# Seven block products in place of eight for five relations of a graph layer, with the low parts of x kept in 16 bits

### Which function is being tuned?

```python
xn = _layernorm(x)                      # x: 1250 x 1024, float32
# _L0_gnn_ref, 8 relations, 20000 edges
out = xn @ root + bias
for r in range(8):                      # weight[r]: 1024 x 1024
    mask = (edge_type == r)
    sums = segment_sum(xn[src] * mask[:, None], dst, num_segments=n)
    cnt = segment_sum(mask, dst, num_segments=n)
    out = out + (sums / maximum(cnt, 1.0)[:, None]) @ weight[r]
z = concatenate([out, xn]) @ w_gate + b_gate
gnn = tanh(out) * z + xn * (1.0 - z)
mix = ...   # linear attention with a Taylor feature map, 8 heads of 16
x = x + gnn + mix
x = x + ffn(_layernorm(x))              # FP4-rounded gate, up and down products
```

### What was edited?

Relations 0 to 4 (FAST = 5) leave the steps. For each, x is seen as 5 pairs of tiles (tile t and tile t + 5) and two halves of its 1024 columns, W as four 512 x 512 blocks, and seven products of block sums are formed with the additions of Strassen's scheme in Winograd's form. Four sums of x (high part float32r, low part float16) are made while x is normalized; the four sums of W are made on VectorE, stored in memory and loaded again as weights ("units": 128 rows of a block of W or of a sum, 140 in all, in a ring of 5; the low parts of even units are made on VectorE, of odd ones on GpSimd). The work is cut in 350 groups of 6 matmuls. The low parts of x are kept as float16 and ScalarE widens 256 columns of them for each group; x is scaled by 4096 and the copies out of PSUM scale back. The full low parts go to memory in the start and come back, with a part of the high ones, before the remaining steps. The result of a product is copied or added in on-chip rows before it is stored. What stood beside steps 10 to 109 now stands beside the groups. Tiles of x come in the order 5, 0, 6, 1 and so on.

```diff
+FAST = 5
 H_REL = 1
-H_ROOT = H_REL + 2 * R
+H_ROOT = H_REL + 2 * (R - FAST)
...
+FS = 4
+NJ = 7
+(J_P2, J_P1, J_P6, J_P5, J_P3, J_P7, J_P4) = range(NJ)
+COPIES = (J_P2, J_P6, J_P5, J_P3)
+ADDS = (J_P1, J_P7, J_P4)
+NGR = FAST * NJ * 2 * NPAIR
+NU = FAST * NJ * FS
+WRING = 5
+XRING = 4
+SHIFT = 100
...
+def unit_high_at(w):
+    return NPAIR * ((w - 1) // 2 - 1) if w % 2 else NPAIR * (w // 2 - 2) + 2
...
-AGG_FROM = (113, 178, NSTEP - 2)
-QUANT_FROM, QUANT_STEPS = 118, 7
+AGG_FROM = (13, 78, NSTEP - 2)
+QUANT_FROM, QUANT_STEPS = 18, 7
...
+            def load_unit(w):
+
+                if w < RAWS:
+                    sp.wait_ge(w_lo, KT)
+                else:
+                    unit_low_done(sp, w - RAWS)
...
+                s = unit_place(w) % RAWS
+                sp.dma_start(RAW[:, s, :], unit_rows(w)).then_inc(raw_in[s], 16)
...
+            fast_rows_stored(sp)
+            sp.wait_ge(grp, NGR)
+            sp.wait_ge(highs_out, 16)
+            for t in range(3, NPAIR):
+                load_lows(t)
+            sp.dma_start(XTH[:, NPAIR:NT, 0:FS, :].bitcast(F32), a21_d).then_inc(highs_in, 16)
+            for t in range(NPAIR, NT):
+                load_lows(t)
...
+            def sum_lows(q):
+
+                pool.wait_ge(sums_hi, q + 1)
+                if q == 0:
+                    pool.wait_ge(w_lo, KT)
+                g.tensor_tensor(SOPL[:, :, 2 * NPAIR * HW + HW * q:2 * NPAIR * HW + HW * q + HW], ST[:, 0:4, :],
+                                SOP[:, :, HW * q:HW * q + HW].bitcast(F32), ALU.subtract).then_inc(sums_lo, 1)
...
+            def bottom_sum(q):
+
+                if q > 0:
+                    dve.wait_ge(sums_hi, q)
+                    dve.wait_ge(sums_lo, q)
+                sum_chain.step(v.tensor_tensor(ST[:, 3, :], ST[:, 4, :], ps[:, 1, :], ALU.add))
+
+            def top_sums(q):
+
+                ch = sum_chain
+                ch.step(v.tensor_tensor(ST[:, 1, :], ST[:, 3, :], ps[:, 2, :], ALU.subtract))
+                v.tensor_tensor(ST[:, 2, :], ps[:, 2, :], ST[:, 4, :], ALU.subtract)
+                v.tensor_tensor(ST[:, 0, :], ps[:, 3, :], ST[:, 1, :], ALU.subtract).then_inc(sums_ready, 1)
...
+            def unit_low(w):
+
+                dve.wait_ge(unit_hi, w + 1)
+                v.tensor_tensor(unit_slot(w)[:, 1, :], RAW[:, unit_place(w) % RAWS, :],
+                                unit_slot(w)[:, 0, :].bitcast(F32), ALU.subtract).then_inc(unit_lo_even, 1)
+
+            def add_group(g):
...
+                dve.wait_ge(grp, g + 1)
+                dve.wait_ge(copied, copy_count(m, {J_P1: J_P2, J_P7: J_P5, J_P4: J_P6}[j], t))
+                at = lower_slot(t) if j == J_P4 else upper_slot(t)
+                v.scalar_tensor_tensor(at, ps[:, 3 + t, :], UNSCALE, at, ALU.mult, ALU.add).then_inc(added, 1)
...
             def transpose_x(t):
                 pe.wait_ge(xn_ready, t + 1)
                 need(pe, xtl_ready, t - 1)
+                if t >= 2 and t % 2 == 0:
+                    pe.wait_ge(sum_step, 2 * (t // 2) - 1)
+                    pe.wait_ge(bottom_copied, t // 2)
+                if t >= 2 and t % 2 == 1:
+                    pe.wait_ge(sums_ready, t // 2)
...
+            def fast_group(g):
+
+                m, j, kp, t = group_of(g)
+                bank = 3 + t
...
+                pe.wait_ge(low_ready, g + 1)
+                for c in range(2):
+                    k = 2 * kp + c
+                    w = (m * NJ + j) * FS + k
+                    if t == 0:
+                        unit_low_done(pe, w)
+                    high = high_side(j, t, k)
+                    low = low_now(g)[:, P * c:P * c + P]
+                    w_high, w_low = unit_slot(w)[:, 0, :], unit_slot(w)[:, 1, :]
+                    for i, (a, b) in enumerate(((high, w_high), (high, w_low), (low, w_high))):
+                        mm = t_.matmul(ps[:, bank, :], a, b, start=(j in OPENS and k == 0 and i == 0),
+                                       stop=(k == FS - 1 and i == 2), skip_group_check=True)
+                    if c == 1:
+                        mm.then_inc(grp, 1)
+                    for v, at in slots_of(g, c):
+                        beside(NT + v, at)
...
+            def spread_low(g):
+
+                m, j, kp, t = group_of(g)
+                need(act, grp, g - XRING + 1)
...
+                a.activation(low_now(g), sides(j, kp, t), ACT.Copy).then_inc(low_ready, 1)
...
-            for n in range(NSTEP):
-                h, t = n // NT, n % NT
+            sum_highs(0)
+            for n in range(NT):
...
+            for g in range(NGR):
+                if g + 2 < NGR:
+                    spread_low(g + 2)
+                if g >= 1:
+                    copy_group(g - 1)
+                for w in UNITS_AT[g]:
+                    unit_high(w)
```

More of the change, by code:

```diff
@@ L105 @@
 COUNTED_AT = COUNT_FROM - (-NOV // KT) + 2
-AGG_FROM = (113, 178, NSTEP - 2)
-QUANT_FROM, QUANT_STEPS = 118, 7
+AGG_FROM = (13, 78, NSTEP - 2)
+QUANT_FROM, QUANT_STEPS = 18, 7
+Q_HI_FROM = NT
+Q_COPIED_FROM = NT
+ATTN_COPIED_FROM = NPAIR
+TH_D_FROM = NPAIR
+XN_D_FROM = NPAIR
+TANH_READY_FROM = NU
+XF_NORMED_FROM = NGR
+MAGIC_READY_FROM = FAST * len(COPIES) * NPAIR
+TH_E_FROM = 3 + 4
+SILU_READY_FROM = NT
+VT_READY_FROM = NT
+ATTN_READY_FROM = NT
+Q_LO_FROM = NPAIR
+TL_D_FROM = 4 * NE
+GATE_COPIED_FROM = NU // 2
+X2_READY_FROM = FAST * len(ADDS) * NPAIR
+MV2_READY_FROM = 4
+H_READY_FROM = 9
+TL_E_FROM = 4 * NT
+WT_LO_FROM = 1
+UT_PS_FROM = NGR
+PROD_D_FROM = NT
+WT_PS_FROM = NT
+XFT_PS_FROM = NT
+GU_PS_FROM = 4
+G_PS_FROM = NT
+REST_READY_FROM = 1
+RSTD2_READY_FROM = NPAIR
+Y_SCALED_FROM = NPAIR
+XF_READY_FROM = NU // 2
+BGATE_IN_FROM = 16
+ROOT_IN_FROM = 16 * FAST
+BIAS_IN_FROM = 16 * FAST
+TILE_IN_FROM = 16 * FAST
+NAT_IN_FROM = 16 * 2 * FAST
+QK_IN_FROM = 16 * 3
 def chunk_tile(q):
@@ L406, in gps_layer @@
         dve_q = sem("dve_q")
-        bgate_in = sem("bgate_in")
+        bgate_in = highs_out
         u_in = [sem(f"u_in{s}") for s in range(3)]
[L410 to L418, removed]
-        dve_d = sem("dve_d")
[L420 to L425, removed]
+        tile_in = lower_out[:2]
+        ut_ps = grp
+        th_d = sums_hi
+        tl_d = pre_done
+        xn_d = lower_kept
+        tanh_ready = unit_hi
+        rest_ready = padded
+        prod_d = key_done
+        gate_copied = unit_lo_even
+        dve_d = sem("dve_d")
+        x2_ready = added
+        mv2_ready = run_ready
+        rstd2_ready = lows_kept
+        nat_in = upper_out[:4]
+        wt_ps = q_ps
         wt_hi = sem("wt_hi")
-        wt_lo = sem("wt_lo")
+        wt_lo = totals_ready
         dve_x = [sem(f"dve_x{j}") for j in range(2)]
         dve_h = sem("dve_h")
-        xf_normed = sem("xf_normed")
+        xf_normed = low_ready
         x_rounded = sem("x_rounded")
[L432 to L440, removed]
+        y_scaled = sums_lo
+        magic_ready = copied
+        xf_ready = unit_lo_odd
+        xft_ps = attn_ps
+        th_e = kvm_ready
+        tl_e = g_used
+        gu_ps = run_ps
+        silu_ready = mix_copied
+        h_ready = kv_parts
         ht_ps = sem("ht_ps")
@@ L517, in raw_rows @@
             if h < H_ROOT:
-                return weight[(h - H_REL) // 2][r, b]
+                return weight[FAST + (h - H_REL) // 2][r, b]
             if h < H_GATE:
@@ new lines, in store_last_sum, with keep_lows, load_lows @@
+            def store_last_sum(e):
+                sp.wait_ge(pre_done, 4 * e + 4)
+                sp.dma_start(wsum_d[e, 3], PRE[:, 0, :]).then_inc(pre_out[0], 16)
+            def keep_lows(i):
+                sp.wait_ge(xtl_ready, i + 1)
+                sp.dma_start(xtl_d[ORDER[i]], XLQ[:, i % 2].rearrange("p k n -> p (k n)").bitcast(F32)).then_inc(
+                    lows_out[i % 2], 16)
+            def load_lows(t):
+                for s in range(2):
+                    sp.wait_ge(lows_out[s], 16 * NPAIR)
+                sp.dma_start(XTL[:, (t + NPAIR) % NT].rearrange("p k n -> p (k n)").bitcast(F32),
+                             xtl_d[t]).then_inc(lows_in[lows_part(t)], 16)
@@ L672, in _ @@
                          allow_slow_non_contiguous=True).then_inc(edges_in, 16)
[L673 to L683, removed]
+            for i in range(NT):
+                if i + 4 < NT:
+                    load_x(i + 4)
+                keep_lows(i)
+                if i == 1:
+                    load_blocks(0)
+                if i == 3:
+                    store_sums(0)
+                if i == 4:
+                    load_last_block(0)
+                    load_unit(0)
+                if i == 5:
+                    store_last_sum(0)
+                    load_blocks(1)
+                    load_unit(1)
+                if i == 6:
+                    store_sums(1)
+                    load_unit(2)
+                if i == 7:
+                    load_last_block(1)
+                if i == 8:
+                    store_last_sum(1)
```

(165 more changed lines are left out.)

703 lines of the change are left out of this document (508 added, 195 removed).

### What did one profiled run look like?

The page is one execution under the profiler, slowest core; times in us unless marked ns, Lnnn a source line. Parts: engine busy times, 40 slices in busy tenths (PEclk is TensorE's granted clock), DMA queues, the critical chain, the costliest instruction groups (busy, mean ns, idle before and its releaser), DMA issues.

```text
span 1564.1 us, 19074 instructions
## 1 busy us (share of the span) xinstructions
PE 1531.9 (98%) x7138; PEld 1252.8 (80%) x7138; DVE 876.9 (56%) x1330; ACT 411.6 (26%) x598; POOL 812.7 (52%) x700
## 2 busy tenths in 40 slices
PE   7999999999999999999999999999999999999998
PEld 6987777777778688887888888888887877888997
DVE  5354222444442320005778888786667774798986
ACT  5421112222222112112222222222222113234231
POOL 5327766667664136557546545455567644233230
PEclk9999999999999999999999999999999999999999
DMA  6332333333333222228777787777899994452111
GB/s 224 103 104 79 84 83 92 112 102 111 103 96 119 72 76 100 83 74 261 275 235 256 262 281 246 258 250 244 285 345 321 313 314 167 182 190 76 41 41 51
DMA packets 120571, 262.48 MB, mean 168 GB/s; under 512 B 23465, under 2 KB 37024, under 8 KB 120472
## 3 DMA queue, kind: packets, MB, share of 16 engines
q1 hardware_dynamic: 48680, 109.34, 20.8%
q0 software_dynamic: 33056, 83.02, 17.6%
q10 hardware_dynamic: 38736, 68.83, 11.9%
HBM read 193.33 MB, written 80.06 MB: 175 GB/s over the span
## 4 chain that ended last, share of the span: by engine, by line
PE 67%; issue 9%; DVE 9%; POOL 6%; DMA 6%; ACT 1%; SPq 0%; ACTq 0%; POOLq 0%; DVEq 0%
PE ps L1900 51%; DMA u_sum<-u_rows 3%; POOL weight_list L939 3%; PE ps L2141 3%; PE ps L2192 2%; POOL WL L890 2%; PE ps L2027 2%; PE ps L2150 1%; PE ps L1983 1%; PE ps L2019 1%; PE ps L2232 1%; POOL source_rows L946 1%; DVE u_sum L1616 1%; DVE source_rows_lo L1600 1%; PE ps L2007 1%
## 5 line engine op out<-in xcount | busy, mean ns | idle before, releaser
L1900 PE MATMUL ps<-WH,XTH 128*128 128x512 f32 (+1 forms) x1680 | 665.8, 396 | 0.5 <-DVE XTL L1111 0.5
L1900 PE MATMUL ps<-WH,XTL 128*128 128x512 f32 (+1 forms) x1680 | 652.0, 388 | 0.0
L1900 PE MATMUL ps<-WL,XTH 128*128 128x512 f32 (+1 forms) x1680 | 651.4, 388 | 0.0
L890 POOL TENSOR_TENSOR WL<-RAW,WH 128x512 fp32r<-128x512 f32 x176 | 235.7, 1340 | 277.6 <-ACT WH L2331 275.5
L1900 PEld LDWEIGHTS ps<-WH,XTH 128*128 128x128 f32 x1680 | 317.2, 189 | 67.3 <-issue 7.1
L1900 PEld LDWEIGHTS ps<-WH,XTL 128*128 128x128 f32 x1680 | 316.1, 188 | 64.3
L1900 PEld LDWEIGHTS ps<-WL,XTH 128*128 128x128 f32 x1680 | 316.8, 189 | 60.5 <-issue 2.4
L946 POOL DMA_INDIRECT source_rows<-relation_rows,row_list x180 | 222.3, 1235 | 212.8 <-DVE u_sum L1616 114.9
L2359 ACT ACTIVATE product_rows<-ps 128x512 f32<-128x512 f32 x180 | 107.5, 597 | 664.8 <-PE ps L1900 602.5
L967 POOL DMA_INDIRECT edge_lists<-edge_words x160 | 196.9, 1231 | 46.4 <-issue 45.1
L1600 DVE SCALAR_TENSOR_TENSOR source_rows_lo<-source_rows,weight_list,source_rows_hi 128x1024 fp32r<-128x1024 f32 x50 | 76.4, 1529 | 202.7 <-issue 139.9
(11 more groups left out here) (330 smaller groups left out, 1484.9 us busy)
## 6 DMA issues: line engine op xcount, KB each, us to landing
relation_rows<-product_rows ACTq DMA_DIRECT2D x160, 256.0 KB
RAW<-in_L_gnn_weight SPq DMA_DIRECT2D x128, 256.0 KB
u_rows<-u_sum SPq DMA_DIRECT2D x20, 512.0 KB
RAW<-in_L_gnn_w_gate SPq DMA_DIRECT2D x32, 256.0 KB
mix_rows<-mix_rows_out ACTq DMA_DIRECT2D x10, 512.0 KB
root_rows<-product_rows ACTq DMA_DIRECT2D x20, 256.0 KB
u_sum<-u_rows SPq DMA_DIRECT2D x10, 512.0 KB, 6.4
bias_rows<-root_rows SPq DMA_DIRECT2D x10, 512.0 KB
```

Source lines behind the costliest of these rows:

```text
L890: g.tensor_tensor(WL[:, h % 2, k, 0:w], RAW[:, q % RAWS, 0:w], WH[:, h % 2, k, 0:w].bitcast(F32), ALU.subtract).then_inc(w_lo, 1)
L1900: mm = t_.matmul(ps[:, bank, 0:w], a[:, t, k, :], b[:, s, k, 0:w], start=(k == 0 and j == 0), stop=(k == KT - 1 and j == 2))
```

### How fast was the old version?

| | |
|---|---|
| median of three runs | 1569.08 us |
| span of the profiled execution | 1564.1 us |
| TensorE busy | 1531.9 us (98%) |
| VectorE busy | 876.9 us (56%) |
| GpSimd busy | 812.7 us (52%) |
| ScalarE busy | 411.6 us (26%) |
| matmuls of the steps (L1900) | 3 x 1680 |
| moved to and from memory | 262.48 MB |

### What happened to the run time?

Run time went up by 2.2%.

The changed kernel takes 1601.3 us (median, 1596.2 to 1607.1) and the kernel before 1567.5 us in the same comparison: ratio 1.022, 95% interval 1.0184 to 1.0256. Predicted were 1525 us, range 1503 to 1558. The profiled execution has a span of 1599.2 us (1564.1 before).

The account below looks back on a forecast made before the run. TensorE was taken to bound the kernel where the change acts. Removed matmuls -68 us, start +12, VectorE's bursts +8 and returning parts of x +4 gave -44 us, so 1525 us, range 1503 to 1558.

Parts of the forecast that it names:

- the 68 us: Relations 0 to 4: 2100 matmuls in place of 2400, all on the path, 300 x 0.227 = 68 us less.
- mostly off the path: Groups of 6 matmuls: added sums, copies and widening fit on other engines beside 1.36 us of TensorE per group.
- one burst of VectorE: Relations 0 to 4: long edge chain on VectorE, only about 11 us of W parts made ahead, about 8 us lost.
- stays: Relations 0 to 4: attention and edge lists beside the products remain as they were; no time charged.
- The start was charged 12 us: Start: x sums load GpSimd about 5.4 us and ScalarE about 2.5 us per tile pair; transposes wait, about 12 us lost.
- The end of the stretch was charged 4 us: End of relations 0 to 4: 5 MB of x parts return before tile 5 of the next column block, about 4 us.
- The strongest way to the other side: All 350 groups: late weight parts, three raw slots, in-order queues; 0.6 us each, 210 us added, about 1710 us; slower 0.08.

### Why was the prediction wrong: the 68 us came, and 103 us were lost beside them?

The forecast was 1525 us from 1569 us; measured were 1601 us. The main cause is VectorE. It received three new duties in the stretch of relations 0 to 4 (the sums of W, every other low part of W, the adding copies), its busy time there rose from 191 to 353 us, and since it works in order, what TensorE waits for stands behind edge lists and attention. With all three duties left out, and the loads and stores of the sums with them, the kernel took 1565.2 us (ratio to before 0.9996), 36 us less than the changed one; with the subtractions of the W sums alone left out, their traffic kept, it took 1578.8 us, 22 us less. The transfer queue waits for VectorE too, before it stores a sum, and no run parts that from VectorE's own time. The losses of 103 us are those of the traces: 66 us in the stretch of relations 0 to 4, 20.5 us in the start before it, 17 us in the rest behind it.

- **The removed work was priced rightly.** 300 matmuls at 0.227 us were to give 68 us. Where only attention keys stand beside the products, a tile went from 13.79 to 12.43 us, exactly six matmuls less. Over the whole stretch 620.0 us became 617.9 us: 2 us in place of 68.
- **The failed step: work on other engines "mostly off the path".** The prediction checked that the new work of the other engines fits, as a mean, in the 1.36 us of a group of six matmuls, and then charged 8 us for one burst of VectorE. The stretch lost 66 us. Of these 37 came back without VectorE's added duties (617.9 us fell to 580.8 us): some 22 with the subtractions of the sums (596.1 us), 3 with their traffic, which is within the noise, and 12 with the low parts and the adding copies. The means did fit, 353 of 618 us, and said nothing. By place, the trace has 27 us at the ten query tiles of the attention (20.5 us each in place of 17.8), 13 us behind the edge lists and 10 us at the head of the stretch, where a load of W stood in the transfer queue behind a store that waited for VectorE (7.1 us idle and 45 matmuls in 12.8 us in place of 10.2 us); the other 16 us are smaller waits.
- **The burst was seen and undersized.** VectorE worked on edge lists for 20 us at a time while parts of W were ready for some 11 us; TensorE had no work for 10.7 us, then ran at the granted clock 0.50 for some microseconds, and 30 matmuls took 9.24 us in place of 6.8 us. That is 13 us for the gap and the clock, where the 8 us had no term for the clock. The gap was still 10.7 us without the subtractions of the sums and was gone when the low parts of W left VectorE too. The sums' turn in VectorE's queue was not charged at all.
- **The work beside the products was taken as "stays".** A query tile goes four times from TensorE to VectorE and back. With 9, 12 and 9 matmuls between two of its rounds in place of 12 each (9 take 2.06 us, 12 took 2.77 us), the round through VectorE (0.73 + 1.14 + 0.20 us and the hops) is no longer hidden. A tile was to fall from 19.9 us to 17.8 us; it took 20.5 us, and 19.4 us even with all new duties gone. So even without them the ten tiles don't get their 2 us each. With some 15 us (ten times 19.39 - 17.85) this is about half of the 29 us that stayed in that run above the 620 - 68 = 552 us that were due; the traces show the wait, and no run changed the spacing. The others stand in its trace as a wait for a block of W at the head of the stretch (4.5 us idle and 45 matmuls in 12.6 us where the pitch gives 10.2 us), one for key features, behind edge lists on VectorE (3.2 us) and one behind a store of a product (2.0 us idle and 42 matmuls in 11.4 us in place of 9.5 us): about 14 us.
- **The start was charged 12 us and took 20.5 us.** The prediction named the sums of x and GpSimd's low parts. With three of four of these low parts left out the products of relation 0 started 3 us sooner (1598.9 us in all); with all sums of x left out, 9 us sooner (1589.6 us in all). So the step had too short a chain: a second one, the first sums of W through memory, lies beside it, in one transfer queue with the tiles of x. Without the sums of W alone the start was 3 us shorter.
- **The end of the stretch was charged 4 us, and the rest took 17 us longer.** The 5 MB of x did not stop a product of TensorE as forecast; they stood ahead of a row block of W in the transfer queue. ScalarE waited 14.3 us for it and GpSimd 14.2 us for ScalarE, and so the next phase, the gathering and summing of rows, began late: its first summing matmuls ended 37.6 us after the first of relation 5 before (723.6 - 686.0) and 51.6 us after it now (755.9 - 704.3), 14 of the 17 us. TensorE waited 22.4 us for rows to sum, in place of 7.3 us. With three row blocks of W put ahead of half of the returning tiles, the wait was 8.3 us and the rest 5 us shorter in the trace; the time, 1597.8 us, is within the uncertainty of the changed kernel's, so this cause is read from the traces and not shown by a run.
- **The strongest way to the other side** was that parts of W come late in every group, through few slots and a transfer queue that waits for stores, at 210 us. Its mechanism was half right and its size far off: parts of W came late at some places, once through a load behind a waiting store (7.1 us) and once through VectorE's turn (10.7 us).

What stays open: whether another spacing of the query rounds would give their 15 us back, what VectorE's time and the transfer queue's waits for it cost apart, how much of the longer rest would go with the returning transfers, and when the products of relation 0 would start with both chains of the start taken away. None of these was tried.

### What carries over to other kernels?

When TensorE is busy all the time and work moves from it to engines that feed it, a mean load of 57% is no proof that it fits: list for the in-order engine its longest uninterrupted piece of old work, and compare it with how far ahead its products are made. Whatever runs hidden between matmuls (a round trip through VectorE, a load) is hidden by their number, so removing matmuls can uncover it; price each such round trip with the new spacing. And what goes out to memory to make room comes back at a phase change, in a queue where the next phase's first load stands behind it.

### What did the runs show of the hardware?

A subtraction of 128x512 on VectorE with both inputs in on-chip memory (SBUF) took 4.98 us in place of 0.69 us while GpSimd ran one operation of 4.94 us; the two end within 0.6 us of each other. Timeline of the changed kernel, VectorE, then GpSimd:

```profile
84.88 0.69 DVE L1546 TENSOR_TENSOR weight_sum_rows<-weight_sum_rows 128x512 f32<-128x512 f32 x1 [0.47 <-DMA weight_sum_rows<-in_L_gnn_weight]
85.61 4.98 DVE L1548 TENSOR_TENSOR weight_sum_rows<-weight_sum_rows 128x512 f32<-128x512 f32 x1
```

```profile
85.10 4.94 POOL L1290 TENSOR_TENSOR x_sum_lo<-x_sums,x_sum_hi 128x2048 f16<-128x2048 f32 x1 [2.85 <-ACT x_sum_hi L2922]
```

The Trainium skill, page "SBUF — State Buffer", section "Who interferes with whom", says that a VectorE instruction with two inputs in SBUF contends with a GpSimd instruction that reads SBUF; this trace agrees, with 4.98 us against 0.69 us for the instruction of the same form that began just before GpSimd's. So GpSimd's long operation costs VectorE's queue too, here right at the start of the groups, ahead of the store and the load behind which TensorE then waited 7.1 us.
